# An attention layer's output projection, written as rounded products of high and low parts

### Which function is being tuned?

```python
xa = x.reshape(b, c, S, ah, S, aw).transpose(0, 2, 4, 3, 5, 1).reshape(b, A, L, c)   # L = 1024, c = 256
qkv = jnp.einsum('balc,adc->bald', xa, W_in) + b_in[None, :, None, :]
q, k, v = jnp.split(qkv, 3, axis=-1)                       # 8 heads of 32
scores = jnp.einsum('balhd,bamhd->bahlm', q * scale, k)
attn = jax.nn.softmax(scores, axis=-1)
o = jnp.einsum('bahlm,bamhd->balhd', attn, v).reshape(b, A, L, c)
o = jnp.einsum('balc,adc->bald', o, W_out) + b_out[None, :, None, :]
y = o + xa
mu = jnp.mean(y, axis=-1, keepdims=True)
var = jnp.mean((y - mu) ** 2, axis=-1, keepdims=True)
y = (y - mu) * jax.lax.rsqrt(var + EPS) * gamma + beta
```

### What does the change do?

The four normalised outputs of a pair's steps are no longer written to `attn` in float32: the product with the reciprocal sums stays in `inv_sum`, ScalarE rounds it to `out_hi`, VectorE writes the remainder to `out_lo` (both float32r). The output weights of all areas are split in the same way once, in the lead-in, stored to a DRAM tensor and loaded per area. Each output projection is then three float32r products for each half of the channels, as the projections `qk` are. To make room in SBUF, `sums` becomes a ring of three half tiles instead of two tiles, and the LayerNorm statistics share other buffers. `FILL` and the tables of places are changed: the fourth output projection, the mean and the variance come later, the centring of both halves comes in one place, the squares and the affine work in others.

```diff
+SRING = 3
 FILL = [
     (0, END, "outproj", 0, LAST), (1, END, "rowsum", 3, LAST), (2, END, "outproj", 1, LAST),
-    (3, END, "outproj", 2, LAST), (4, END, "outproj", 3, LAST), (5, MID, "maxrow", 1, CUR),
-    (5, END, "mean", 0, LAST), (6, END, "v", (0, 1), NEXT), (8, END, "qk", 0, NEXT),
-    (9, END, "rowsum", 0, CUR), (10, END, "qk", 1, NEXT), (11, END, "var", 0, LAST), (12, END, "v", (1, 2), NEXT),
-    (13, MID, "maxrow", 2, CUR), (14, END, "qk", 2, NEXT), (16, END, "qk", 3, NEXT),
-    (17, END, "rowsum", 1, CUR), (18, END, "v", (3, 1), NEXT), (20, END, "v", (4, 2), NEXT),
-    (21, MID, "maxrow", 3, CUR), (22, END, "v", (6, 2), NEXT), (24, END, "qk", 4, NEXT),
+    (4, END, "outproj", 2, LAST), (5, MID, "maxrow", 1, CUR), (5, END, "outproj", 3, LAST),
+    (6, END, "v", (0, 1), NEXT), (7, END, "mean", 0, LAST), (8, END, "qk", 0, NEXT),
+    (9, END, "rowsum", 0, CUR), (10, END, "qk", 1, NEXT), (12, END, "v", (1, 2), NEXT),
+    (13, MID, "maxrow", 2, CUR), (14, END, "qk", 2, NEXT), (15, END, "var", 0, LAST), (16, END, "qk", 3, NEXT),
+    (17, END, "rowsum", 1, CUR), (18, END, "v", (3, 2), NEXT), (20, END, "v", (5, 2), NEXT),
+    (21, MID, "maxrow", 3, CUR), (22, END, "v", (7, 1), NEXT), (24, END, "qk", 4, NEXT),
...
-X_HIGH, X_LOW = {(1, 4): (0, 1)}, {(1, 2): (0,), (3, 2): (1,)}
+X_HIGH, X_LOW = {(1, 4): (0, 1)}, {(1, 2): (0,), (5, 2): (1,)}
...
-CENTRE, SQUARES = {(8, 2): (0,), (9, 2): (1,)}, {(9, 4): (0, 1)}
+CENTRE, SQUARES = {(9, 2): (0, 1)}, {(11, 4): (0,), (13, 4): (1,)}
 SPREAD = (17, 2)
-RESCALE, AFFINE = {(24, 2): (0,), (25, 2): (1,)}, {(25, 4): (0, 1)}
+RESCALE, AFFINE = {(23, 2): (0,), (24, 2): (1,)}, {(25, 4): (0, 1)}
+
+OUT_HIGH, OUT_LOW = {0: (15, 4), 1: (19, 4), 2: (27, 4), 3: (3, 4)}, {0: (16, 2), 1: (21, 2), 2: (29, 2), 3: (3, 2)}
+WO_AT = 11
...
+        wo_split = nc.dram_tensor("wo_split", (2, P, AREAS * CT * CHANNELS), F32, kind="Internal").ap()
...
-        sums = sb("sums", [P, 2, TILE])
-        attn = sb("attn", [P, CT, TOKENS])
+        sums = sb("sums", [P, SRING, TILE // 2])
+        out_hi = sb("out_hi", [P, CT, TOKENS], F32R)
+        out_lo = sb("out_lo", [P, CT, TOKENS], F32R)
...
+        def sum_cols(pair, step, a, b):
+            h = a // (TILE // 2)
+            return sums[:, (2 * (STEPS * pair.off + step) + h) % SRING, a - h * TILE // 2:b - h * TILE // 2]
...
             def load_wo(a):
-                sp.dma_start(wo[:, :, :], w_out[a].rearrange("t p n -> p t n")).then_inc(wo_loaded, 16)
+                cols = slice(a * CT * CHANNELS, (a + 1) * CT * CHANNELS)
+                for k, w in enumerate((wo_hi, wo_lo)):
+                    sp.dma_start(w[:, :, :].bitcast(F32).rearrange("p t n -> p (t n)"), wo_split[k][:, cols]
+                                 ).then_inc(wo_loaded, 16)
...
                     sp.wait_ge(x_freed, turn.filled("bias", 0) + 1)
+                    sp.wait_ge(wo_all_hi_made, 1)
+                    sp.dma_start(wo_split[0], wo_all_hi).then_inc(wo_stored, 16)
+                    sp.wait_ge(wo_all_lo_made, 1)
+                    sp.dma_start(wo_split[1], wo_all).then_inc(wo_stored, 16)
+                    sp.wait_ge(wo_stored, 32)
                     load_wo(0)
...
(gpsimd)
-                    if s >= 2:
-                        pool.wait_ge(x_filled, turn.filled("rowsum", s - 2) + 1)
-                    elif LAST in turn.has:
-                        pool.wait_ge(x_filled, turn.filled("rowsum", 3) + s)
...
-                            acc = sums[:, s % 2, cols]
+                            acc = sum_cols(p, s, cols.start, cols.stop)
+                            if t == 1:
+                                ago = 2 if cols.start < TILE // 2 else 1
+                                if s >= ago:
+                                    pool.wait_ge(x_filled, turn.filled("rowsum", s - ago) + 1)
+                                elif LAST in turn.has and s + 1 == ago:
+                                    pool.wait_ge(x_filled, turn.filled("rowsum", 3) + 1)
+                                elif LAST in turn.has:
+                                    pool.wait_ge(x_filled, turn.filled("rowsum", 3))
...
(scalar)
+                for i, at in OUT_HIGH.items():
+                    whose = LAST if i == STEPS - 1 else CUR
+                    if whose in turn.has and (u, place) == at:
+                        act.wait_ge(o_normed, turn.whose(whose).at(STEPS, i + 1))
+                        act.activation(out_hi[:, i // 2, i % 2 * HALF:(i % 2 + 1) * HALF], inv_sum[:, :], ACT.Copy
+                                       ).then_inc(out_hi_made, 1)
...
(vector)
-                        dve.tensor_tensor(attn[:, i // 2, i % 2 * HALF:(i % 2 + 1) * HALF], ps_o[:, :],
-                                          inv_sum[:, :], ALU.mult).then_inc(o_normed, 1)
+                        dve.tensor_tensor(inv_sum[:, :], ps_o[:, :], inv_sum[:, :], ALU.mult).then_inc(o_normed, 1)
...
+                for i, at in OUT_LOW.items():
+                    whose = LAST if i == STEPS - 1 else CUR
+                    if whose in turn.has and (u, place) == at:
+                        cols = slice(i % 2 * HALF, (i % 2 + 1) * HALF)
+                        dve.wait_ge(out_hi_made, turn.whose(whose).at(STEPS, i + 1))
+                        dve.tensor_tensor(out_lo[:, i // 2, cols], inv_sum[:, :], out_hi[:, i // 2, cols].bitcast(F32),
+                                          ALU.subtract).then_inc(out_lo_made, 1)
...
(tensor)
+            OUT_TERMS = ((wo_hi, out_hi), (wo_hi, out_lo), (wo_lo, out_hi))
...
-                        pe.wait_ge(o_normed, pair.at(STEPS, 3 + half))
-                    ins = pe.matmul(bank, wo[:, t, m * P:(m + 1) * P],
-                                    attn[:, t, half * HALF:(half + 1) * HALF], start=(t == 0), stop=(t == CT - 1))
+                        pe.wait_ge(out_lo_made, pair.at(STEPS, 3 + half))
+                    for k, (wt, ot) in enumerate(OUT_TERMS):
+                        ins = pe.matmul(bank, wt[:, t, m * P:(m + 1) * P], ot[:, t, half * HALF:(half + 1) * HALF],
+                                        start=(t == 0 and k == 0), stop=(t == CT - 1 and k == len(OUT_TERMS) - 1))
```

More of the change, by code:

```diff
@@ L177, in build @@
         probs = sb("probs", [P, PRING, TILE])
-        sums = sb("sums", [P, 2, TILE])
-        attn = sb("attn", [P, CT, TOKENS])
+        sums = sb("sums", [P, SRING, TILE // 2])
+        out_hi = sb("out_hi", [P, CT, TOKENS], F32R)
+        out_lo = sb("out_lo", [P, CT, TOKENS], F32R)
         inv_sum = sb("inv_sum", [P, HALF])
-        stat_q = sb("stat_q", [P, QUARTER])
-        stat_t = sb("stat_t", [P, HALF])
-        stat_v = sb("stat_v", [P, QUARTER])
         inv_col = sb("inv_col", [P, HALF // 32])
@@ L189, in build @@
         bqk = sb("bqk", [P, 2 * CT])
-        wo = sb("wo", [P, CT, CHANNELS])
+        wo_hi = sb("wo_hi", [P, CT, CHANNELS], F32R)
+        wo_lo = sb("wo_lo", [P, CT, CHANNELS], F32R)
         bv = sb("bv", [P, AREAS, CT])
@@ L199, in build @@
         row_neg = sb("row_neg", [P, 2, CHUNKS])
-        max_hi = sb("max_hi", [CHUNKS, P], F32R)
-        max_lo = sb("max_lo", [CHUNKS, P], F32R)
+        max_rows = sb("max_rows", [32 + CHUNKS, P], F32R)
+        max_hi, max_lo = max_rows[0:CHUNKS, :], max_rows[32:32 + CHUNKS, :]
         x_raw = scratch[:, :, :]
         square, stat_all = scratch[:, 0, :], scratch[:, 1, :]
-        wo_all = attn[:, :, :].rearrange("p t n -> p (t n)")
-        raw = [probs[:, 0, 0:WCOLS], y[:, :, :].rearrange("p t n -> p (t n)")[:, 0:WCOLS], sums[:, 0, 0:WCOLS], sums[:, 1, 0:WCOLS]]
+        stat_q, stat_v = square[:, 0:QUARTER], square[:, QUARTER:2 * QUARTER]
+        wo_all, wo_all_hi = v[:, 1, :, :].rearrange("p k n -> p (k n)"), y[:, :, :].rearrange("p t n -> p (t n)")
+        raw = [probs[:, 0, 0:WCOLS], y[:, :, :].rearrange("p t n -> p (t n)")[:, 0:WCOLS]]
+        raw += [sums[:, :, :].rearrange("p r n -> p (r n)")[:, k * WCOLS:(k + 1) * WCOLS] for k in range(2)]
         spare = q_stack[:, 1, :, :, :].bitcast(F32).rearrange("p l h n -> p (l h n)")
@@ L227, in build @@
         wo_all_loaded = sem("wo_all_loaded")
+        wo_all_hi_made = sem("wo_all_hi_made")
+        wo_all_lo_made = sem("wo_all_lo_made")
+        wo_stored = sem("wo_stored")
+        out_hi_made = sem("out_hi_made")
+        out_lo_made = sem("out_lo_made")
         x_hi_made = sem("x_hi_made")
@@ L397, in emit @@
                         sp.wait_ge(out_stored, 16 * p)
-                    sp.wait_ge(wo_loaded, 32 * (area + 1))
+                    sp.wait_ge(wo_loaded, 48 * (area + 1))
                     sp.dma_start(y[:, :, :], x[p].rearrange("t p n -> p t n")).then_inc(res_loaded, 16)
@@ L476, in projected @@
                         first, count = i
+                        if turn.edge(0) and n == turn.filled("v", (0, 1)):
+                            act.wait_ge(wo_stored, 32)
                         act.activation(v[:, par, first:first + count, :].rearrange("p a b -> p (a b)"),
@@ L505, in others @@
```

(19 more changed lines are left out.)

### What did one profiled run look like?

One profiled execution on the slowest core, in us unless ns is written; L12 is line 12 of the kernel. 1 busy time (PEld: TensorE's weight loads), 2 busy tenths in 40 slices (PEclk: granted clock), 3 DMA queues, 4 the chain that ended last, 5 costly groups with the idle time before them and its releaser, 6 DMA issues.

```text
span 4231.6 us, 62442 instructions
## 1 busy us (share of the span) xinstructions
PE 4131.3 (98%) x23200; PEld 2379.5 (56%) x23200; DVE 3307.9 (78%) x3333; ACT 2709.2 (64%) x4868; POOL 3839.7 (91%) x1865
## 2 busy tenths in 40 slices
PE   8999999999999999999999999999999999999997
PEld 5555555555555555555555555555555555555552
DVE  6777887777887788877778877878777788778774
ACT  4666666666666666666666666666666666666664
POOL 3999999999999999999999999999999999999996
PEclk8999999999999999999999999999999999999997
DMA  5323334323343233343332432333432324323321
GB/s 168 81 71 71 80 86 101 84 73 87 77 101 96 71 71 82 85 100 91 81 76 74 100 96 72 70 84 83 116 89 70 77 70 101 96 75 70 82 71 45
DMA packets 173198, 356.57 MB, mean 84 GB/s; under 512 B 32992, under 2 KB 72032, under 8 KB 172896
## 3 DMA queue, kind: packets, MB, share of 16 engines
q1 hardware_dynamic: 172896, 352.58, 34.1%
HBM read 77.21 MB, written 38.27 MB: 27 GB/s over the span
## 4 chain that ended last, share of the span: by engine, by line
PE 81%; DVE 9%; POOL 3%; ACT 3%; issue 2%; DMA 0%; SPq 0%; POOLq 0%; ACTq 0%; DVEq 0%
PE ps_s L674 22%; PE ps_o L702 20%; PE ps_m L689 18%; PE ps_x L767 7%; PE ps_x L748 5%; DVE row_neg L643 5%; POOL sums L446 3%; PE ps_x L778 3%; ACT probs L523 2%; DVE y L624 2%; PE ps_x L726 1%; PE ps_x L732 1%; PE ps_x L756 1%; DVE parts L560 1%; DVE inv_sum L591 1%
## 5 line engine op out<-in xcount | busy, mean ns | idle before, releaser
L446 POOL TENSOR_TENSOR sums<-sums,probs 128x1024 f32<-128x1024 f32 x1280 | 3037.4, 2412 | 107.6 <-ACT probs L523 105.3
L523 ACT ACTIVATE probs<-ps_s 128x512 f32<-128x512 f32 x4096 | 2285.8, 598 | 1237.4 <-PE ps_s L674 1227.8
L643 DVE TENSOR_REDUCE row_neg<-ps_m 128x1 f32<-128x1024 f32 x2048 | 2439.1, 1213 | 727.5 <-PE ps_m L689 723.3
L674 PE MATMUL ps_s<-q_stack,k_stack 98*128 98x512 f32 x4096 | 1581.8, 443 | 50.4 <-ACT probs L523 42.1
L674 PEld LDWEIGHTS ps_s<-q_stack,k_stack 98*128 98x128 f32 x4096 | 732.7, 188 | 778.8 <-issue 355.7
L689 PE MATMUL ps_m<-k_stack,q_stack 96*128 96x512 f32 x4096 | 1136.2, 398 | 6.1 <-DVE row_neg L643 3.2
L702 PE MATMUL ps_o<-probs,v 128*32 128x512 f32 x8192 | 993.0, 603 | 0.0
L446 POOL TENSOR_TENSOR sums<-probs 128x512 f32<-128x512 f32 x512 | 738.1, 1472 | 244.8 <-ACT probs L523 244.7
L689 PEld LDWEIGHTS ps_m<-k_stack,q_stack 96*128 96x128 f32 x4096 | 773.4, 190 | 193.3 <-DVE row_neg L643 28.1
L702 PEld LDWEIGHTS ps_o<-probs,v 128*32 128x32 f32 x8192 | 214.6, 109 | 447.6 <-issue 406.1
L748 PE MATMUL ps_x<-attn,wo 128*128 128x512 f32 x500 | 253.5, 598 | 0.8 <-DVE attn L595 0.8
(11 more groups left out here) (102 smaller groups left out, 2074.1 us busy)
## 6 DMA issues: line engine op xcount, KB each, us to landing
q_stack<-parts SPq DMA_DIRECT2D x256, 256.0 KB, 4.1
k_stack<-parts SPq DMA_DIRECT2D x256, 256.0 KB, 4.4
scratch<-in_x SPq DMA_DIRECT2D x32, 1024.0 KB, 5.7
q_stack<-parts SPq DMA_DIRECT2D x256, 128.0 KB, 4.4
k_stack<-parts SPq DMA_DIRECT2D x256, 128.0 KB, 4.0
y<-in_x SPq DMA_DIRECT2D x32, 1024.0 KB, 5.0
scratch<-stat_q SPq DMA_DIRECT2D x256, 128.0 KB, 2.7
out_y<-y SPq DMA_DIRECT2D x32, 1024.0 KB, 6.9
```

The lines of the kernel that those rows point to most:

```text
L446: pool.tensor_tensor(acc, first, probs[:, u % PRING, cols], ALU.add).then_inc(summed, 1)
L523: act.activation(probs[:, u % PRING, j * HALF:(j + 1) * HALF], ps_s[:, j % 2, :], ACT.Exp, scale=SCALE).then_inc(exp_done, 1)
L643: dve.tensor_reduce(row_neg[:, step % 2, c:c + 1], ps_m[:, c % 2, :], mybir.AxisListType.X, ALU.max, negate=True).then_inc(chunk_maxed, 1)
L674: pe.matmul(ps_s[:, j % 2, :], k_stack[0:ROWS, s // 2, j, t * P:(t + 1) * P], q_stack[0:ROWS, s // 2, s % 2, j, :], start=True, stop=True) ...
```

### How fast was the old version?

| | |
|---|---|
| time, median of 3 | 4231.94 us |
| time of the profiled execution | 4233.46 us |
| its span | 4231.6 us |
| granted TensorE clock, mean | 0.99 of full speed |
| PE (TensorE matmul) busy | 4131.3 us, 98% |
| POOL (GpSimd) busy | 3839.7 us, 91% |
| DVE (VectorE) busy | 3307.9 us, 78% |
| ACT (ScalarE) busy | 2709.2 us, 64% |
| chain that ended last, by engine | PE 81%, DVE 9%, POOL 3%, ACT 3% |
| ACT squares (L501) waiting for DVE centring (L624) | 70.6 us in 32 waits |
| ACT affine (L504) waiting for DVE rescaling (L627) | 68.6 us in 32 waits |
| DMA in the first of 40 slices (106 us each) | 168 GB/s |

### Did it help?

New time over old: 1.2233, so slower.

The changed kernel takes 5177.36 us (median of 4, 5176.32 to 5179.65) against 4232.06 us before: a ratio of 1.2233 with a 95% interval of 1.2212 to 1.2254. It is 945 us slower.

The account below looks back on a forecast made before the run. The prediction took TensorE, busy for 98% of the span, to bound the kernel: 4232 - 37 - 31 + 29 + 6 = 4199 us, 8 times in 10 between 4172 and 4240 us; slower had a chance of 0.12.

Parts of the forecast that it names:

- The step that failed: Rounding to high and low parts goes to ScalarE (64% busy) and VectorE (78%), with no time in the sum.
- The output projection: On TensorE's queue, three float32r products take 2.36 us instead of 2.65 us: 0.29 us saved each, 37 us in all.
- The two waits of the LayerNorm: Waits of the square and the affine work, costing TensorE 0.49 us each per pair, both go: 31 us saved.
- The two centrings in one place: Both centrings, 1.88 us each, precede the transpose that empties the fill bank; TensorE loses 0.9 us, 29 us in all.
- The lead-in: Storing 2.1 MB of split weights before the main work costs at most 12 us, taken as 6 us.
- The sum of the rest: The whole forecast for the changed kernel, 4232 - 37 - 31 + 29 + 6 = 4199 us.
- The strongest way to the other side: VectorE's queue in slots 9 to 11 delays fill and row maxima, costing 83 us; the kernel takes 4268 us.

### Why was the prediction wrong?

The main cause of the 945 us: the change puts a VectorE subtract with two SBUF inputs into the middle of GpSimd's runs of additions, and there it does not start before the run ends. The 128 subtracts took 1010.5 us; at 0.68 us, the fastest, they would take 87 us, so 923 us of it was waiting. The kernel before with two such subtracts a pair added and nothing else took 4936 us instead of 4234 us. With the subtract cut to 16 of 512 columns the changed kernel still took 5109 us; with GpSimd's additions at half their width, and so with gaps, the subtracts fell to 0.83 us in the median.

Point by point:

- **The step that failed** was the sentence that the rounding to high and low parts "goes to ScalarE (64% busy) and VectorE (78%), which have room": it gave VectorE's part, the 128 subtracts, no time on the path. A busy share says how much time an engine has, not whether an operation can start. VectorE did have the 0.68 us; in three of the four places it could not use them while GpSimd ran. And the wait is not VectorE's alone: the row maxima queue behind the subtract, and TensorE, two chunks ahead of them, stood still for 8.96 us of an 11.73 us hold.
- **The clock came on top.** Behind such a standstill the granted clock was 0.50, and 16 records of the product with V took 3.53 us instead of 1.92 us. In the mean it was 0.898 against 0.99. The size can be estimated from a run that makes the same matrix products without the holds (a one-input transpose instead of the subtract, the low part left at zero, and the two other displaced two-input operations out of GpSimd's runs, one of them, the rescale, by going back to its old place): there TensorE was busy for 4096.0 us of a span of 4192.4 us, in the changed kernel for 4336.9 us of 5175.2 us. Of the 983 us between the two spans 742 us are TensorE's standstill, and 241 us are work that took longer, which I put down to the clock. The prediction had no term for it.
- **The output projection** was sized at 0.29 us saved each, 37 us in all. The stretch of score products around one of them went from 2.65 to 2.35 us: right.
- **The two waits of the LayerNorm.** ScalarE's squares waited for a centring, its affine work for a rescale, and both held up the exponentials and so TensorE; each was put at 0.49 us a pair, 31 us in all. TensorE's waits for exponentials before score products were 42.1 us in the kernel before, 14.7 us of them in the slots behind the squares and 20.0 us in those behind the affine work, and 12.6 us in the changed kernel, none of them behind the squares and 4.7 us behind the affine work: right.
- **The two centrings in one place** were forecast to cost 29 us, at 1.88 us each. They cost far less: 1.2 us each, the next fill undelayed and 0.16 us of wait for a row maximum behind them. With the ring of three halves GpSimd waits for the row sums (215.3 us in all), and it stands idle in that wait when the centrings begin, so no addition keeps them out.
- **The lead-in** was put at 6 us; the first exponential came 1.8 us later, at 65.44 us instead of 63.67 us.
- **The sum of the rest** was 4199 us. The run just named, with the transpose, took 4195 us, 0.96% less than the kernel before beside it (4237 us). So the rest of the change does bring a small gain, about as large as forecast, but that the two numbers lie so near is in part luck: the 29 us for the centrings hardly came, and about half of the 31 us, the affine work's, is not in that run, where that work waits for the rescale again (79.5 us, against 68.6 us before and 16.1 us in the changed kernel).
- **The strongest way to the other side** was named at 4268 us, by VectorE's congestion in slots 9 to 11: the right engine, but the wrong place and cause, and 36 us above the kernel before instead of 945 us.

The warning stood in the trace before. The same 128x1024 operation with two SBUF inputs took 1.22 us where GpSimd was idle when it began, and mostly 1.88 to 2.2 us where an addition was under way; one rescale in the last pair took 14.72 us. Two of the three lines with such operations (count, then shortest, median and longest in ns):

```profile
L619 DVE TENSOR_TENSOR x_lo<-scratch,x_hi x64: 1219/2174/2772, 9.1 to 3951.1; 128x1024 fp32r<-128x1024 f32 x64
...
L627 DVE TENSOR_TENSOR y<-y,scratch x64: 1215/1550/14722, 289.1 to 4224.7; 128x1024 f32<-128x1024 f32 x64
```

The prediction took the 1.88 us as the price of a centring; 0.66 us of it was a wait for GpSimd.

### What carries over to other kernels?

Before work is put on VectorE, look at what GpSimd does at that very moment: two-input operations on SBUF tiles belong where GpSimd stands idle or waits for its inputs, not inside a run of its additions. When the same operation shows two durations in a trace, find out what the long one waited for, and ask whether the new place has the same bound. An operation held up costs what stands behind it on its queue, and if TensorE is among that, the lower clock after the pause too.

### What did the runs show of the hardware?

- A VectorE operation with two SBUF inputs and GpSimd's additions exclude each other. A subtract of 16 columns still took 7.4 us in the mean, while a transpose with one SBUF input took 0.70 us and the product of a PSUM tile with an SBUF tile 0.67 us, also amid the additions. GpSimd waits too: in the kernel before 31 of the 128x1024 additions took from 2.6 to 3.37 us, every one of them beside such a VectorE operation; those beside none took at most 2.44 us. The Trainium skill, page "SBUF — State Buffer", section "SBUF: two separate sides", calls the port pair that the two share an exclusive lock, which a VectorE operation with two SBUF inputs needs against a GpSimd operation that reads SBUF, and which the first to start keeps for the whole instruction. This case's traces agree as to which operations are held (11.2 us for the subtract added to the kernel before, 0.70 us for the transpose).
- The hold is not bounded by one GpSimd instruction. The subtract that took 11.73 us was issued during one addition, was passed over by four more of some 2.35 us each and ended 0.54 us after the last. From that section of the Trainium skill one would expect a wait for the one GpSimd instruction under way, as the 2.16 us of the kernel before look; the measurement decides.
- When VectorE gets in between two additions and when it is passed over goes with how far GpSimd is behind. Worked out from the times in the traces of the kernel before and of the run with the subtract added to it: wherever it got in, the exponentials that the next addition needed had been ready for at most 0.77 us when the current addition began; wherever it was passed over, for 1.0 us or more. In the changed kernel the passed-over ones had 2.7 us in the median, with a few exceptions either way. No run varied this lag by itself, so it is an observation and not a shown cause.
